# PSUM banks handed out by the plan, and the order of stages searched anew, in a convolution, attention and expert kernel

## The chip, the cores and the metric

The kernel runs on one core of a Trainium2 chip. TensorE (PE) multiplies into PSUM, which has eight banks of 128 x 512 fp32; VectorE (DVE) and ScalarE (ACT) read the banks, GpSimd (POOL) works on SBUF and issues indirect DMAs, SyncE (SP) issues the other DMAs. The metric is the device time of one execution in microseconds (us).

## The reference, cut to what matters

```python
# x: (8, 128, 16, 16), eight images of 256 positions and 128 channels
h = group_norm(x)                                   # 32 groups
q, k, v = conv1x1(h, wq), conv1x1(h, wk), conv1x1(h, wv)
x = x + conv1x1(softmax(q.T @ k * 128 ** -0.5) @ v, wp)      # per image
t = x as tokens                                     # (8, 256, 128)
t = t + attention(layer_norm(t))                    # 8 heads of 16, per image
g = layer_norm(t) @ Wg                              # 8 experts, the top 2 by token
t = t + sum over the top 2 of weight * (silu(n @ W[e]) * (n @ V[e])) @ W2[e]     # n = layer_norm(t)
```

All of it is fp32 by meaning. Most products are made of three fp32r products of a high and a low part, which is why so many steps split a tile in two.

## The kernel before

The eight images are worked in four pairs, p = 0 to 3. The work of a pair is cut into small stages, each of which runs on several engines in turn: for score stage S(u) of one head, PE multiplies into a bank, DVE takes the row maximum, ACT the exponential; stage R(u) lets DVE take a reciprocal and POOL scale; stage T(u) transposes the result on PE and ACT copies it to SBUF. There are 16 units u in a pair. The stages form six lists:

- conv: the first block (norm, q, k, v, S0, S1, R0, R1, T0, T1, AV, proj) and the layer norm ahead of the attention (split1, mean1, var1, root1, diag1, bc1)
- pre: the products q0 to k3 and v of the attention, nine on PE; for q and k, ACT makes a masked copy (L762) and DVE the final one (L1043), both from the bank
- score: S and R; turn: T; mix: AV(0) to AV(3), and Wo after each two
- post: the second layer norm and the routing (mean2, var2, xrows, gate, pick, rank, rows, cols, table, gates). Here xrows transposes the tokens for ACT to scale and store, gate makes the logits, rank counts each token's place, rows (DVE) and cols (POOL) make blocks of zeros and ones, and table multiplies them into a table of slots.

Two more lists hold preparations: Z, the splits of the attention weights on DVE, and W0 to W4, the early expert weights (SP loads, ACT makes the high part, DVE the low part by `split`, L1139 and L1142). W5 to W7 follow the plan at fixed places.

`plan()` orders the stages when the program is built. It keeps one queue for each pair of an engine and a list, with written-down durations, and takes again and again the stage with the least `begin - LEADS[list][pair]`. Each engine then executes its stages in that order, and waits on semaphores where data is not there. `begin` takes account of a PE stage's bank: a list has its fixed banks (`BANKS`) and uses them in turn, so a stage waits until the reader of the stage before it in that bank is done. In the run `free()` makes the same wait on PE. The last pair's post stages alternate between bank 7 and the bank of pre. After the bank's wait PE issues the stage's keep-up matmuls (`keep_up`, L1246: products of a constant tile, for TensorE's clock) into the same bank, and then waits for the stage's data.

After the plan, DVE lays out the expert tiles (`lay_out_tiles`, within the last table stage), PE turns the slots (L1412), DVE makes the row lists, POOL gathers rows, and 39 tiles of 128 rows run through their experts with fixed uses of all eight banks. The combine ends the kernel.

Of the kernel before, what the change touches and what calls it, by code (L numbers as in the profile page):

```python
# [12 lines left out]
NP = BATCH // PAIR  # L13
# [6 lines left out]
TT = TP // 128  # L20
# [3 lines left out]
HT = HEADS * HD * STACK // 128  # L24
# [47 lines left out]
for _k in range(2):  # L72
# [4 lines left out]
LISTS = dict(conv={**CONV, **LN1}, pre=PRE, score=SCORE, turn=TURN, mix=MIX, post=POST)  # L77
# [4 lines left out]
HOPS = dict(pe=0.24, act=0.19, dve=0.16, pool=0.15, sync=0.1)  # L82
# [1 line left out]
KEEP_UP_TIME = 0.226  # L84
P_BUFS = 4

BANKS = dict(score=(0, 1), turn=(2,), mix=(3,), conv=(4, 5), pre=(6,), post=(7,))


TOPK = 2  # L90
# [23 lines left out]

LEADS = dict(post=(-0.29, 0.06, -0.04, 3.33), weights=(0, 0, 0, -0.15), prepare=(-0.61, 0, 0, 0), mix=(-0.13, -0.18, 0.14, -0.07),
             turn=(0.44, 0.1, 0.18, 0.35), score=(-0.08, 0.07, 0.08, 0.14), pre=(0.18, 0.06, 0.27, 0.06), conv=(0.64, 0.22, 0.13, 0.17))

# [13 lines left out]
RINGS = {name: [(p, s) for p, s in in_order(name) if "pe" in stages[s][0]] for name, stages in LISTS.items()}  # L135


def bank_number(name, n):

    if name == "post" and RINGS[name][n][0] == NP - 1:  # L140
        return (BANKS["post"] + BANKS["pre"])[n % 2]
    return BANKS[name][n % len(BANKS[name])]


def user_before(name, p, s):

    n = RINGS[name].index((p, s))
    same = [k for k in range(n) if bank_number(name, k) == bank_number(name, n)]
    if same:
        return RINGS[name][same[-1]]  # L150
    return None


def list_of(s):

    kind = s.rstrip("0123456789")
    return {"S": "score", "R": "score", "T": "turn", "AV": "mix", "Wo": "mix"}.get(
        kind, "post" if s in POST else "conv" if s in LN1 else "pre")


def plan():
# [6 lines left out]
    for name, stages in LISTS.items():  # L168
        for p, s in in_order(name):
# [22 lines left out]
            for engine, length in engines.items():  # L192
                more = []
                if engine == "pe":

                    user = user_before(name, p, s)
                    if user:
                        q, user = user
                        more.append((name, q, user, list(stages[user][0])[-1]))
                g = UNITS * p + int(s[1:]) if name in ("score", "turn") else 0  # L200
                if s[0] == "S" and name == "score" and engine == "act" and g >= P_BUFS:
                    more.append(("turn", (g - P_BUFS) // UNITS, f"T{(g - P_BUFS) % UNITS}", "pe"))
# [26 lines left out]
    for n in range(PREPARE):  # L229
        put("dve", "prepare", 0, f"Z{n}", 1.3, [("conv", 0, "normhi", "dve")])  # L230
    done, free_at, order = {}, {}, []
    while any(queues.values()):
        best = None
        for (engine, name), queue in queues.items():
            if queue and all(x in done for x in queue[0][2]):
                key, length, needs = queue[0]
                kept = KEEP_UP_TIME * KEEP_UP.get((key[1], key[2]), 0) * (engine == "pe")
                begin = max([free_at.get(engine, 0) + kept]
                            + [done[x] + HOPS[x[3]] + SAME * (x[3] == engine) for x in needs])
                rank = (begin - LEADS[name][key[1]], key[1])  # L240
                if best is None or rank < best[0]:
                    best = rank, engine, name, begin
        _, engine, name, begin = best
        key, length, _ = queues[engine, name].pop(0)
        done[key] = free_at[engine] = begin + length
        order.append((begin, engine, name, key[1], key[2]))
    return sorted(order)


PLAN = plan()  # L250


def build(nc, x, gn_w, gn_b, wq0, bq0, wk0, bk0, wv0, bv0, wp0, bp0,
# [4 lines left out]
    with ctx:  # L258
# [177 lines left out]
        def bank_of(p, s, name=None):  # L436

            name = name or list_of(s)
            return bank[bank_number(name, RINGS[name].index((p, s)))]

        def stage_done(eng, p, s, name=None):

# [3 lines left out]

        gate_bank, lin_bank, ht_bank = bank[0:2], bank[2:4], bank[4:6]
        x_bank, y_bank = bank[6], bank[7]

        def raw_of(e):  # L450

# [399 lines left out]
        def _(dve):  # L851
# [294 lines left out]
            def tlink(ins):  # L1146

                count[0] += 1
                ins.then_inc(tiles_chain, 1)
                dve.wait_ge(tiles_chain, count[0])  # L1150
# [24 lines left out]


            dve.wait_ge(slots_turned, 1)
            tlink(v.tensor_scalar(out_row[:], bank[3][:, 0:TILES], float(ROWS), None, ALU.add))
            v.tensor_scalar(in_row[:], out_row[:], 1, None, ALU.logical_shift_right).then_inc(slots_ready, 1)
            for e in range(EARLY, E):  # L1180
                split(e)
# [52 lines left out]
        def _(pe):  # L1234
# [8 lines left out]
            def keep_up(o, count):  # L1243

                for _ in range(count):
                    m.matmul(o[:], idle_x[:, 0:128], idle_x[:], start=True, stop=True)  # L1246
# [19 lines left out]

            def free(name, p, s):

                before_ = user_before(name, p, s)
                if before_:  # L1270
                    q, user = before_
                    sem_, per, value = (l0_read if name == "conv" and user in CONV else l1_read)(user)
                    pe.wait_ge(sem_, per * q + value)
                elif bank_of(p, s, name) is bank[BANKS["pre"][0]] and name == "post":
                    pe.wait_ge(l1_qk, 2 * HT * NP)

            def l0(p, s):
                free("conv", p, s)
# [128 lines left out]


            pe.wait_ge(rows_ready, 1)
            keep_up(bank[4], 2)  # L1410
            pe.wait_ge(l1_table, NP)
            m.matmul(bank[3][:, 0:TILES], slot_table[:], row_of_tile[:], start=True, stop=True).then_inc(slots_turned, 1)  # L1412

            def turn(n):

# [92 lines left out]
```

## Time and profile before

| what | value |
|---|---|
| three runs | 426.51, 426.61 and 428.63 us, median 426.61 |
| profiled execution | 426.69 us, of it 424.9 us from the first to the last instruction |
| PE, DVE, ACT, POOL busy | 86%, 72%, 57%, 50% of the span |
| mean granted clock of TensorE | 0.936 of full speed (2.4 GHz) |
| planned stages, up to the last pair's last Wo | 18 to 253 us |
| last pair's routing, layout, last weight splits | 253 to 290.5 us |
| expert tiles | 290.9 to 403 us |
| combine and store | to 424.9 us |

Busy time counts an instruction from its start to its end; of matmuls the end is modelled. A timeline row gives start, length, engine, line and operation, and in brackets how long the engine was idle before and whose semaphore ended that. PEld is TensorE's weight load, which runs ahead of the matmuls. Some matmul records can be missing. In stretches PEclk is the granted clock as a share of full speed, so 0.50 is the lower of its two levels, 1.2 GHz.

### The profile page before, as it was taken

To read this page: it belongs to the slowest core of one execution; us is meant where nothing else is said; L and a number is where in the kernel's file an instruction comes from. 1 tells how busy PE (TensorE), PEld (TensorE's weight loads), DVE (VectorE), ACT (ScalarE), POOL (GpSimd) and SP (SyncE) were. 2 spreads that over 40 slices of the span, in tenths; PEclk is the share of its full clock that TensorE was granted. 3 is DMA by queue.
4 is the path that set the end of the run, shared out by engine and by line. 5 is a ranking of instruction groups with operands and counts; after the bars stand their busy time and mean duration, and the time that the engine had idled before them with its cause. 6 is when DMAs were issued, how large, how long until landed. Compare 5 with 4: busy or idle time off the path is not lost.

```text
span 424.9 us, 7449 instructions
## 1 busy us (share of the span) xinstructions
PE 366.4 (86%) x2252; PEld 265.6 (63%) x2277; DVE 306.7 (72%) x848; ACT 241.2 (57%) x631; POOL 211.9 (50%) x233
## 2 busy tenths in 40 slices
PE   6758779999999899999989768867999999999924
PEld 2344546676766665667656535334888988888812
DVE  3774557876766866887777982597888888888816
ACT  1133258798598778978777842502555454454404
POOL 5131335564475544466375370156477677776320
PEclk8688999999899999999999978879999999999965
DMA  5100000000000000000500357001111111110026
GB/s 132 27 3 2 0 0 2 1 2 2 0 2 0 2 1 27 2 1 2 149 26 1 100 150 223 25 0 37 30 49 43 38 46 40 46 41 23 18 78 220
DMA packets 19446, 16.89 MB, mean 40 GB/s; under 512 B 4778, under 2 KB 16306, under 8 KB 19408
## 3 DMA queue, kind: packets, MB, share of 16 engines
q1 hardware_dynamic: 16912, 12.21, 9.7%
q0 software_dynamic: 2496, 4.21, 3.3%
q8 instruction: 20, 0.33, 0.3%
q14 instruction: 18, 0.15, 0.1%
HBM read 12.66 MB, written 4.65 MB: 41 GB/s over the span
## 4 chain that ended last, share of the span: by engine, by line
PE 50%; DVE 26%; ACT 12%; issue 5%; DMA 3%; POOL 2%; SPq 0%; ACTq 0%; POOLq 0%; DVEq 0%
PE bank L1239 8%; PE bank L1240 6%; PE bank L1241 6%; PE bank L1462 6%; PE bank L1246 5%; ACT p L772 5%; PE bank L1453 4%; PE bank L1330 3%; DVE nmax L1054 3%; PE bank L1464 2%; DVE wf L1139 2%; PE bank L1364 2%; PE bank L1373 2%; ACT neg_hi L762 2%; ACT pt L782 2%
## 5 line engine op out<-in xcount | busy, mean ns | idle before, releaser
L664 POOL TENSOR_TENSOR p<-p,rinv 128x512 f32<-128x512 f32 x64 | 66.5, 1042 | 63.4 <-DVE rinv L1060 63.3
L1246 PE MATMUL bank<-idle_x 128*128 128x512 bf16 x229 | 77.4, 445 | 10.9 <-ACT pt L782 3.9
L772 ACT ACTIVATE p<-bank,nmax 128x256 f32<-128x256 f32 x128 | 60.2, 483 | 9.5 <-DVE nmax L1054 8.9
L1246 PEld LDWEIGHTS bank<-idle_x 128*128 128x128 bf16 x254 | 25.2, 111 | 49.5 <-issue 18.9
L681 POOL DMA_INDIRECT ys_dram<-diag,out_row x39 | 39.5, 1013 | 29.9 <-PE bank L1419 19.4
L674 POOL DMA_INDIRECT ln<-xs_dram,in_row x39 | 41.0, 1051 | 18.0 <-issue 11.3
L833 ACT ACTIVATE p<-bank 128x512 f32<-128x512 f32 x39 | 23.3, 599 | 42.0 <-PE bank L1241 42.0
L782 ACT COPY pt<-bank 128x512 f32<-128x512 f32 x64 | 38.2, 597 | 10.3 <-PE bank L1330 9.9
L1054 DVE TENSOR_REDUCE nmax<-bank 128x2 f32<-128x512 f32 x64 | 43.0, 672 | 0.8 <-PE bank L1364 0.8
L1330 PE MATMUL bank<-ident,p 128*128 128x128 f32 x256 | 39.2, 276 | 2.7 <-issue 1.4
L1193 DVE SCALAR_TENSOR_TENSOR p<-p,bank 128x512 f32<-128x512 f32 x39 | 26.8, 688 | 19.7 <-ACT p L833 19.6
L1330 PEld LDWEIGHTS bank<-ident,p 128*128 128x128 f32 x256 | 31.8, 143 | 7.8 <-POOL p L664 1.3
L1239 PE MATMUL bank<-wf,neg_hi 128*128 x78 | 33.0, 423 | 2.4 <-DVE neg_hi L1186 2.3
L1364 PE MATMUL bank<-wf 64*128 64x256 f32 x128 | 30.5, 329 | 1.6 <-ACT p L772 0.8
L1240 PE MATMUL bank<-wf,neg_hi 128*128 x78 | 30.9, 396 | 0.0
L1241 PE MATMUL bank<-wf,neg_hi 128*128 x78 | 30.7, 394 | 0.0
L1043 DVE SCALAR_TENSOR_TENSOR wf<-bank,bqk,neg_hi 128x512 fp32r<-128x512 f32 x32 | 24.0, 749 | 8.7 <-ACT neg_hi L762 8.4
L1364 PEld LDWEIGHTS bank<-wf 64*128 64x128 f32 x128 | 18.0, 184 | 16.1 <-issue 11.7
L772 ACT ACTIVATION_READ_ACCUMULATOR p<-bank,nmax 128x1 f32 x128 | 27.1, 212 | 0.0
L1060 DVE RECIPROCAL rinv<-sum 128x2 f32<-128x2 f32 x64 | 10.4, 162 | 22.4 <-ACT p L772 22.1
L826 ACT CAST neg_hi<-bank 128x128 fp32r<-128x128 f32 x39 | 10.4, 266 | 25.3 <-PE bank L1419 25.3
L1462 PE MATMUL bank<-wf,t_hi 128*128 x80 | 21.1, 340 | 0.7 <-DVE diag L1215 0.7
(270 smaller groups left out, 951.9 us busy)
## 6 DMA issues: line engine op xcount, KB each, us to landing
pt<-ys_dram SPq DMA_DIRECT2D x4, 512.0 KB, 5.4
stream<-in_x SPq DMA_DIRECT2D x4, 256.0 KB, 3.4
xs_dram<-w_raw SPq DMA_DIRECT2D x4, 256.0 KB, 2.6
p<-in_L_ffn_W SPq DMA_DIRECT2D x4, 256.0 KB, 4.7
pt<-in_L_ffn_W SPq DMA_DIRECT2D x4, 256.0 KB, 3.9
out<-stream SPq DMA_DIRECT2D x4, 256.0 KB, 2.2
xc<-in_L_ffn_W SPq DMA_DIRECT2D x3, 256.0 KB, 2.7
sq<-in_L_ffn_V SPq DMA_DIRECT2D x3, 256.0 KB, 3.1
```

The lines of the kernel that those rows point to most:

```text
L664: g.tensor_tensor(out=p1[:, u % P_BUFS], in0=p1[:, u % P_BUFS], op=ALU.mult, in1=rinv1[:, u, :].unsqueeze(2).to_broadcast([128, KT, HW])). ...
L674: g.indirect_dma_start(x_tok[:, n % XBUFS], None, xs_dram, bass.IndirectOffsetOnAxis(ap=in_row[:, n:n + 1], axis=0), bounds_check=TOK - 1, ...
L772: a.activation(p1[:, u % P_BUFS, q], sc[:, q], ACT.Exp, bias=nmax1[:, u, q:q + 1], accum_out=sum1[:, u, q:q + 1]).then_inc(l1_exp, 1)
L782: a.copy(pt1[:, k % 2, :, j, :], bank_of(p, s)[:].rearrange("p (k q) -> p k q", k=KT)).then_inc(l1_pt, 1)
L1054: v.tensor_reduce(nmax1[:, u], bank_of(p, s)[:].rearrange("p (q k) -> p q k", q=KT), AX.X, ALU.max, negate=True).then_inc(l1_max, 1)
L1239: m.matmul(out_, l_hi, r_hi, start=start, stop=False)
L1240: m.matmul(out_, l_hi, r_lo, start=False, stop=False)
L1241: return m.matmul(out_, l_lo, r_hi, start=False, stop=stop)
L1246: m.matmul(o[:], idle_x[:, 0:128], idle_x[:], start=True, stop=True)
L1330: i = m.transpose(o[:, at:at + 128], p1[:, u % P_BUFS, q, k * 128:(k + 1) * 128], ident[:])
L1364: i = m.matmul(o[:, q * HW:(q + 1) * HW], qk_st[p % 2][rows, 0, t, at:at + 128], qk_st[p % 2][rows, 1, t, b * HW:(b + 1) * HW], start=True ...
L1462: m.matmul(y_bank[:, 0:2 * C], f_hi[n % 2][:, at], w[:, c].rearrange("p w d -> p (w d)"), start=c == 0, stop=False)
```

## The change

A list no longer has banks of its own. `HOLDS` says how many banks a list may hold at once in the plan's arithmetic: turn and pre two (before: one each), the others as before; together ten, more than there are. For each PE stage the plan takes, of the eight banks, the one that comes free first by its own times, notes it in `BANKS`, and notes in `USERS` which stage held it before. `free()` waits for the reader of that stage, of whichever list. A bank's reader is now named by `reader()`: DVE for v, gate, mean and bc, else the last engine of the stage. All `LEADS` are new. The product that turns the slots, and two keep-up matmuls before it, take a bank that the last table and xrows do not hold, and PE waits for the last xrows before the first expert tile.

```diff
-BANKS = dict(score=(0, 1), turn=(2,), mix=(3,), conv=(4, 5), pre=(6,), post=(7,))
+HOLDS = dict(score=2, turn=2, mix=1, conv=2, pre=2, post=1)
-LEADS = dict(post=(-0.29, 0.06, -0.04, 3.33), weights=(0, 0, 0, -0.15), prepare=(-0.61, 0, 0, 0), mix=(-0.13, -0.18, 0.14, -0.07),
-             turn=(0.44, 0.1, 0.18, 0.35), score=(-0.08, 0.07, 0.08, 0.14), pre=(0.18, 0.06, 0.27, 0.06), conv=(0.64, 0.22, 0.13, 0.17))
+LEADS = dict(post=(0.442, -0.008, -0.057, 19.669), weights=(0.0, 0.0, 0.0, -0.687), prepare=(-2.207, 0.0, 0.0, 0.0), mix=(0.746, 0.84, -0.012, 0.232),
+             turn=(1.074, 0.603, 0.183, 0.247), score=(1.203, 0.571, 0.366, 0.41), pre=(0.942, 0.466, 0.496, 0.138), conv=(-0.75, 1.583, 0.8, 0.436))
...
 def user_before(name, p, s):
     n = RINGS[name].index((p, s))
-    same = [k for k in range(n) if bank_number(name, k) == bank_number(name, n)]
-    if same:
-        return RINGS[name][same[-1]]
-    return None
+    held = 2 if name == "post" and p == NP - 1 else HOLDS[name]
+    return RINGS[name][n - held] if n >= held else None
...
+def reader(name, p, s):
+    kind = s.rstrip("0123456789")
+    return name, p, s, "dve" if kind in ("v", "gate", "mean", "bc") else list(LISTS[name][s][0])[-1]
...
+                taken = []
+                if engine == "pe":
+                    freed = sorted((done[holder[n][1]] + HOPS[holder[n][1][3]], n) if n in holder else (0, n)
+                                   for n in range(8) if n not in holder or holder[n][1] in done)
+                    taken = freed[:1]
+                    if not taken:
+                        continue
+                    begin = max(begin, taken[-1][0])
...
+        for n in taken:
+            users[key[:3]] = holder[n][0] if n in holder else None
+            banks[key[:3]] = n
+            holder[n] = key[:3], reader(*key[:3])
...
             def free(name, p, s):
-                before_ = user_before(name, p, s)
-                if before_:
-                    q, user = before_
-                    sem_, per, value = (l0_read if name == "conv" and user in CONV else l1_read)(user)
+                if USERS[name, p, s]:
+                    held, q, user = USERS[name, p, s]
+                    sem_, per, value = (l0_read if held == "conv" and user in CONV else l1_read)(user)
                     pe.wait_ge(sem_, per * q + value)
-                elif bank_of(p, s, name) is bank[BANKS["pre"][0]] and name == "post":
-                    pe.wait_ge(l1_qk, 2 * HT * NP)
...
             pe.wait_ge(rows_ready, 1)
-            keep_up(bank[4], 2)
+            keep_up(slots_bank, 2)
             pe.wait_ge(l1_table, NP)
-            m.matmul(bank[3][:, 0:TILES], slot_table[:], row_of_tile[:], start=True, stop=True).then_inc(slots_turned, 1)
+            m.matmul(slots_bank[:, 0:TILES], slot_table[:], row_of_tile[:], start=True, stop=True).then_inc(slots_turned, 1)
+            pe.wait_ge(l1_xs, TT * NP)
```

## Rows read from the trace of the kernel before

**Rows 1.** The page, part 1: busy us, share of the span, instructions.
```profile
PE 366.4 (86%) x2252; PEld 265.6 (63%) x2277; DVE 306.7 (72%) x848; ACT 241.2 (57%) x631; POOL 211.9 (50%) x233
```

**Rows 2.** The page, part 4: the chain that ended last, by engine.
```profile
PE 50%; DVE 26%; ACT 12%; issue 5%; DMA 3%; POOL 2%; SPq 0%; ACTq 0%; POOLq 0%; DVEq 0%
```

**Rows 3.** Stretches: length, busy us of PE, PEld, DVE, ACT, POOL; PEclk; DMA.
```profile
55.00:108.00 53.00, 48.17 (x298) 34.43 (x302) 37.26 (x90) 42.95 (x117) 26.01 (x24) 0.99 0.01 1
108.00:157.00 49.00, 46.59 (x308) 33.62 (x313) 35.23 (x89) 38.98 (x111) 26.17 (x25) 0.97 0.00 1
157.00:208.00 51.00, 47.83 (x346) 33.55 (x356) 38.59 (x131) 43.35 (x133) 28.29 (x31) 1.00 0.04 10
240.00:253.00 13.00, 7.89 (x66) 5.25 (x67) 12.62 (x35) 6.98 (x17) 8.59 (x10) 0.91 0.43 123
```

**Rows 4.** Waits of the whole span: total us, times, longest us.
```profile
PEld bank L1246 <- ACT pt L782: 7.8, 14, 1.2
...
PE bank L1246 <- ACT pt L782: 3.9, 7, 1.0
...
PE bank L1330 <- POOL p L664: 1.1, 3, 0.5
```

**Rows 5.** Timeline of PE, 54 to 92: start, us, instruction, [idle before].
```profile
60.15 1.04 PE L1246 MATMUL bank<-idle_x 128*128 128x512 bf16 x4 [0.70 <-DVE wf L1043]
...
66.37 0.33 PE L1239 MATMUL bank<-wv_hi,wf 128*128 128x128 f32 x1 [0.39 <-DVE wf L1043]
...
71.78 0.50 PE L1239 MATMUL bank<-wf,wqk_hi 128*128 128x512 f32 x1 [0.22 <-DVE wf L1043]
```

**Rows 6.** Chain that ended last, 55 to 108: start, us, what.
```profile
58.53 0.79 ACT neg_hi L762
...
59.34 0.76 DVE wf L1043
```

**Rows 7.** Timeline of PE, 247 to 293.
```profile
258.76 1.89 PE L1246 MATMUL bank<-idle_x 128*128 128x512 bf16 x8 [0.61 <-DVE slot_table L1131]
...
264.37 0.95 PE L1384 MATMUL bank<-wg_sb,xc 128*128 128x8 f32 x8
267.51 4.67 PE L1246 MATMUL bank<-idle_x 128*128 128x512 bf16 x13 [2.18 <-ACT w_raw L798]
272.04 0.37 PE L1392 MATMUL bank<-chosen,before_r 128*128 128x40 f32 x1
...
280.92 0.70 PE L1402 MATMUL bank<-o_hi,neg_hi 128*128 128x128 f32 x4 [3.30 <-POOL o_lo L659]
281.42 1.06 PE L1402 MATMUL bank<-o_lo,neg_hi 128*128 128x128 f32 x4
```

**Rows 8.** Stretches in the last pair's tail, columns as in rows 3.
```profile
265.30:267.50 2.20, 0.03 (x1) 0.00 (x0) 1.89 (x19) 1.19 (x6) 0.00 (x0) 1.00 0.00 0
269.00:270.50 1.50, 1.50 (x5) 0.61 (x4) 0.00 (x0) 1.50 (x4) 0.00 (x0) 0.50 0.15 44
```

**Rows 9.** Timeline of DVE, 250 to 293.
```profile
268.35 0.19 DVE L1092 TENSOR_TENSOR chosen<-gw 128x32 fp32r<-128x32 f32 x1
...
277.17 0.68 DVE L1139 TENSOR_TENSOR wf<-xc,wf 128x512 fp32r<-128x512 f32 x1
...
279.07 0.15 DVE L1154 TENSOR_TENSOR counts<-next_slot,region 128x8 f32<-128x8 f32 x1
...
283.00 0.24 DVE L1171 TENSOR_SCALAR row_of_tile<-tile_row,iota_part 128x39 f32<-128x39 f32 x1
...
283.96 0.17 DVE L1099 COPY gates<-gd 128x8 f32<-128x8 f32 x1
284.66 0.20 DVE L1178 TENSOR_SCALAR out_row<-bank 128x39 int32<-128x39 f32 x1 [0.53 <-PE bank L1412]
...
289.80 0.68 DVE L1142 TENSOR_TENSOR wf<-p,wf 128x512 fp32r<-128x512 f32 x1
```

**Rows 10.** Timeline of POOL, 240 to 293.
```profile
277.38 3.39 POOL L659 TENSOR_SCALAR o_lo<-iota_col,slot_at 128x128 fp32r<-128x128 f32 x4
```

More of the change, by code:

```diff
@@ L135 @@
 RINGS = {name: [(p, s) for p, s in in_order(name) if "pe" in stages[s][0]] for name, stages in LISTS.items()}
[L138 to L142, printed above, removed]
 def user_before(name, p, s):
     n = RINGS[name].index((p, s))
-    same = [k for k in range(n) if bank_number(name, k) == bank_number(name, n)]
-    if same:
-        return RINGS[name][same[-1]]
-    return None
+    held = 2 if name == "post" and p == NP - 1 else HOLDS[name]
+    return RINGS[name][n - held] if n >= held else None
 def list_of(s):
@@ L198, in plan @@
                         q, user = user
-                        more.append((name, q, user, list(stages[user][0])[-1]))
+                        more.append(reader(name, q, user))
                 g = UNITS * p + int(s[1:]) if name in ("score", "turn") else 0
@@ L231, in plan @@
     done, free_at, order = {}, {}, []
+    holder, banks, users = {}, {}, {}
     while any(queues.values()):
@@ L239, in plan @@
                             + [done[x] + HOPS[x[3]] + SAME * (x[3] == engine) for x in needs])
+                taken = []
[6 more added lines that the diff above has]
+                    begin = max(begin, taken[-1][0])
                 rank = (begin - LEADS[name][key[1]], key[1])
                 if best is None or rank < best[0]:
-                    best = rank, engine, name, begin
-        _, engine, name, begin = best
+                    best = rank, engine, name, begin, [n for _, n in taken]
+        _, engine, name, begin, taken = best
         key, length, _ = queues[engine, name].pop(0)
         done[key] = free_at[engine] = begin + length
+        for n in taken:
+            users[key[:3]] = holder[n][0] if n in holder else None
+            banks[key[:3]] = n
+            holder[n] = key[:3], reader(*key[:3])
         order.append((begin, engine, name, key[1], key[2]))
-    return sorted(order)
-PLAN = plan()
+    return sorted(order), banks, users
+PLAN, BANKS, USERS = plan()
 def build(nc, x, gn_w, gn_b, wq0, bq0, wk0, bk0, wv0, bv0, wp0, bp0,
@@ L438, in bank_of @@
             name = name or list_of(s)
-            return bank[bank_number(name, RINGS[name].index((p, s)))]
+            return bank[BANKS[name, p, s]]
         def stage_done(eng, p, s, name=None):
@@ L448, in build @@
         x_bank, y_bank = bank[6], bank[7]
+        slots_bank = next(b for n, b in enumerate(bank) if n not in (BANKS["post", NP - 1, "table"], BANKS["post", NP - 1, "xrows"]))
         def raw_of(e):
@@ L1177, in _ @@
             dve.wait_ge(slots_turned, 1)
-            tlink(v.tensor_scalar(out_row[:], bank[3][:, 0:TILES], float(ROWS), None, ALU.add))
+            tlink(v.tensor_scalar(out_row[:], slots_bank[:, 0:TILES], float(ROWS), None, ALU.add))
             v.tensor_scalar(in_row[:], out_row[:], 1, None, ALU.logical_shift_right).then_inc(slots_ready, 1)
```

## The prediction, written before the change was run

> **What bounds the kernel now.** I read the busy shares first. PE has the largest, 86% [rows 1], but that is a mean over a planned part (to about 284 us), an expert loop that the change leaves alone, and a combine at the end. The chain that ended last is half PE, a quarter DVE, an eighth ACT [rows 2], so no engine is the bound throughout. The stretches say where it changes [rows 3]. While pairs overlap (55 to 208 us) PE is busy 48.17 of 53, 46.59 of 49 and 47.83 of 51 us: 10.4 us idle in 153. At the end of the last pair (240 to 253 us) PE is busy 7.89 of 13 and DVE 12.62: there DVE's queue sets the pace and PE's waits are mostly its shadow.
>
> Then the waits, as the edit is about them [rows 4]. A stage on PE first waits for its bank, then issues its keep-up matmuls into that bank, then waits for data. So a bank wait shows as a wait of L1246 or of a stage's first matmul for whoever read the bank last. For the transpose stages (one bank) this is L1246 for ACT's copy L782: 3.9 us on the array, 7.8 on its weight loads, which run ahead. That is small beside 427 us; a gain must come from places where a bank wait lies on the chain. I find three.
>
> **The change, part by part.** The profiled execution took 426.69 us (span 424.9, 1.8 around it), 0.1 above the median of 426.61; the sum goes against 426.69. The edit adds and removes no computing instruction and no DMA: it changes for whom PE waits, which bank it writes, and the order of the stages on each queue.
>
> **Ramp, q and k of the first pair.** All q, k and v stages share one bank, so each begins after the previous one was read by ACT (0.79) and DVE (0.76) [rows 6]. Between 55 and 78 us the chain makes this detour; PE is visibly idle for it 0.70, 0.39 and 0.22 us [rows 5]. With two banks the next product runs during the detour. Lower bound: the visible idle, 1.3 us. Upper bound: three whole detours, 3 x 1.55 = 4.65. What is late next is ACT, which must copy each product anyway, and PE has only 4.8 us idle in the whole stretch [rows 3]; I take 2.0, near the lower end.
>
> **Transposes.** Two banks let the keep-up matmul and the transposes of T(u+1) run while ACT still copies T(u). At most the 3.9 us of array idle [rows 4] come back; nothing does where DVE is the pace (240 to 253 us) or the probabilities from POOL come last. I take 1.5. The lists mix and post keep one bank, score and conv two, in the plan's arithmetic; on the chip PE waits only for the last reader of the physical bank that the plan names, the one free longest. So a hold of one no longer makes PE wait in the run. I give that no gain of its own.
>
> **Tail of the last pair, rank.** In the old ring xrows(3) and rank(3) have the same bank, so the keep-up matmuls of rank, 14 by the code, wait for ACT's reading of xrows. PE is idle 2.18 us after gate ends at 264.37 + 0.95 = 265.3; the 13 recorded then take 4.67 us and rank begins at 272.04 [rows 7]. The granted clock is 1.00 up to 267.5 and 0.50 from 269 [rows 8]: half speed. Rank's data, `chosen`, was ready at 268.35 + 0.19 = 268.54 [rows 9], so keep-up matmuls alone hold it. With a bank free for long they follow gate at once. At the full-speed pace (8 in 1.89 us at 258.76 [rows 7]) 14 take 3.3 us and end at 268.6, when the data is there. Gain 272.04 - 268.65 = 3.4 us. If the clock still falls, at 0.36 each they end at 270.3: lower bound 1.7. Everything behind is a serial chain (DVE ranks, POOL and DVE blocks, table, layout, splits), so it all moves. I take 3.4.
>
> The Trainium skill (TensorE: Matmul & The Clock Gate, section A second HAM failure mode: psum-queue depth-cycling) says that cycling through banks, with small idles between groups of matmuls, made the clock swing between its two levels in one kernel. That speaks against handing banks round; here clock 1.00 held over 157 to 208 us with lists already rotating [rows 3], and the one fall that I use stands behind an idle that a fixed bank caused.
>
> **Tail, mean.** mean2(3) waits 0.61 us for the bank of table(2) [rows 7]; gone: 0.6.
>
> **Tail, DVE.** The lead of the last post list goes from 3.33 to 19.669, that of the weights from -0.15 to -0.687. So where both can run, the plan puts the split of weight 4 behind the last table instead of ahead of the layout of the tiles. Now it stands from 277.17 to 279.07, 1.9 us, ahead of the layout, which ends at 283.24 [rows 9]. From there DVE copies the table and makes the gates (to 284.13, 0.9 us), idles 0.53 while the slots turn on PE, and runs without a gap from 284.66 to 290.48, 5.8 us, to the end of the last split, just ahead of the first expert product [rows 9]. Moved, the split shortens none of this and opens a gap: the layout would end at 281.3, but the table needs POOL's blocks (until 280.77 [rows 10]) and its own matmuls, from 280.92 to about 282.5 [rows 7]. So DVE idles 1.2 us, and 282.5 + 0.9 + 1.9 + 5.8 = 291.1 against 290.5: the new gap is longer than the 0.53 that it saves. Net loss about 0.7; the slots have turned by then. Bounds: -1.9 if the split lands in a gap of DVE earlier; +2.6 if weight 3 is pushed back too (1.9 more). I take +0.7.
>
> **Order searched anew.** No row prices an order. Its gain is at most the rest of PE's idle in the overlapped pairs, 10.4 - 2.0 = 8.4 us; its loss is the rival below. I take 0.
>
> **Added waits.** The wait for xrows ahead of the first expert transpose is over: ACT finished before PE resumed at 267.5, more than 20 us early. A bank now passes between lists, so PE can wait for a reader of another list with everything behind it on PE. A pair has 65 PE stages by the code, one per 0.78 us of 51 us; a bank held some 2.5 us (0.9 product and 1.6 detour) means about three of eight in use, so the longest free one has been free for microseconds. Cost 0, unless a reader is later than planned by that much.
>
> Sum: -2.0 - 1.5 - 3.4 - 0.6 + 0.7 = -6.8; 426.69 - 6.8 = 419.9 us.
>
> **Rivals.**
> (1) The bank waits were cover. ACT and DVE read the same products in the same queues, so what PE gains waits for them. For it: DVE's 12.62 of 13 us [rows 3]. Against it: the rank step, whose data lay ready. With ramp and transposes at nothing, rank at 1.7, mean 0.6 and weight 3 pushed back as well (+2.6), 426.7 - 2.3 + 2.6 = 427.0 us: no change. The Trainium skill (TensorE: Matmul & The Clock Gate, section HAM oscillation — how this bites in real kernels) reports a kernel where double-buffering PSUM gave no further gain, 126.6 to 125.5 us. Chance 0.15.
>
> (2) Slower: transposes placed too early. With one bank T(u+1) could not stand close behind T(u); with two, the plan may set it there by a POOL time of 1.0 us. Where POOL's product is late, PE stands at T(u+1), with the next scores queued behind it, and DVE's maximum, ACT's exponential and POOL wait for those. Before, this wait is 1.1 us in 3 times, 0.37 each [rows 4]. The gain of 6.8 is gone at 0.106 us for each of the 64 units, and it is slower by over 0.5% from 0.14. If every second unit waits 0.37, that adds 11.8 to the forecast: 431.7 us. Against it: POOL is busy only half the span [rows 1], and banks freed earlier give it more lead. Chance 0.12.
>
> (3) PE runs ahead and then stands longer, and the clock falls in the overlapped pairs. 10 us of its work at half speed cost 10 us more: 429.9 us. Against it: a clock of 0.97 to 1.00 over 55 to 208 us, and the keep-up matmuls stay. Chance 0.03.
>
> **How the numbers follow.** The forecast, a gain over 0.5% (2.1 us, about what a measurement of this kernel can tell from no change), has 0.70: 419.9 us, from 412.2 (transposes at 3.9, ramp at 4.65, the split in a gap, 426.69 - 14.5) to 424.5. Rival 1 is the 0.15 of no change. Rivals 2 and 3 make 0.15 slower. The range 412 to 428 takes in rival 1 and leaves out the two slow ones and a search that found over 14 us.
>
> **What would show it.** Ramp: the waits of L1239 and L1246 for DVE L1043 gone before 78 us, and the second pair's scores sooner. Transposes: no wait of L1246 for L782. Rank: its 14 keep-up matmuls right behind gate, at about 0.23 us each, and rank within 0.2 us of `chosen`. DVE tail: the split of weight 4 behind the gates, and a gap of about 1.2 us ahead of the copy of the table. The prediction is wrong if waits for POOL L664 at the transposes grow past 5 us, if the clock of a middle stretch falls under 0.95, or if the planned part is shorter and the tail longer by as much.

## The result, and the profile after

The changed kernel takes 411.94 us (median; 411.19 to 416.47) against 426.56 for the kernel before: a ratio of 0.9671 [0.9604, 0.9739], 14.6 us less. The forecast was 419.9 with a range from 412.0; the gain is a little over twice the one foretold. The execution that was profiled is the longest of its five, 416.47 us (span 414.6); the others took 411.2 to 412.2. Executions in which a kernel ran over 1.5% above its fastest, at a lower clock, are left out of the ratios.

The page, part 1 of the changed kernel, answers to [rows 1], and its part 4 to [rows 2]: PE's share is one point higher, and the chain leaves ACT (12 to 8%) and DVE for PE, issue and POOL.

```profile
PE 362.6 (87%) x2254; PEld 268.4 (65%) x2277; DVE 310.0 (75%) x848; ACT 239.4 (58%) x631; POOL 210.4 (51%) x233
```

```profile
PE 52%; DVE 24%; ACT 8%; issue 8%; POOL 4%; DMA 3%; SPq 1%; POOLq 0%; ACTq 0%; DVEq 0%
```

The same three stretches of the overlapped pairs as the first three of [rows 3] (length, then busy us of PE, PEld, DVE, ACT, POOL, the granted clock, DMA):

```profile
55.00:108.00 53.00, 50.07 (x343) 35.97 (x346) 39.46 (x90) 45.31 (x128) 28.50 (x28) 1.00 0.01 2
108.00:157.00 49.00, 45.39 (x280) 33.95 (x285) 39.21 (x123) 35.74 (x100) 25.07 (x28) 0.90 0.02 7
157.00:208.00 51.00, 45.75 (x311) 33.99 (x319) 41.36 (x128) 39.03 (x122) 31.65 (x34) 0.97 0.12 37
```

More of DVE's work lies in each than in [rows 3], and the clock falls to 0.90 in the middle one, where it was 0.97. Of the waits of [rows 4] those of keep-up matmuls (now L1259) for ACT's copy (now L795) are gone from the array. The wait for POOL's probabilities at the transposes (now L1340) has grown from 1.1 to 2.4 us (total us, times, longest us):

```profile
PE bank L1340 <- POOL p L677: 2.4, 4, 1.3
```

The tail, which answers to [rows 7], on PE (start, us, instruction, idle before it):

```profile
250.10 2.60 PE L1259 MATMUL bank<-idle_x 128*128 128x512 bf16 x8 [0.24 <-POOL o_lo L672]
...
253.38 2.12 PE L1259 MATMUL bank<-idle_x 128*128 128x512 bf16 x9
...
259.22 0.95 PE L1394 MATMUL bank<-wg_sb,xc 128*128 128x8 f32 x8
260.25 2.97 PE L1259 MATMUL bank<-idle_x 128*128 128x512 bf16 x13
263.43 0.29 PE L1402 MATMUL bank<-chosen,before_r 128*128 128x40 f32 x1 [0.22 <-DVE chosen L1105]
...
271.52 0.64 PE L1412 MATMUL bank<-o_hi,neg_hi 128*128 128x128 f32 x4 [2.58 <-POOL o_lo L672]
...
280.50 0.49 PE L1252 MATMUL bank<-wf,neg_hi 128*128 x1 [1.13 <-DVE neg_hi L1199]
```

The recorded keep-up matmuls of rank start right behind gate, 2.97 us for 13, which is 0.23 each, at full clock (stretch, columns as above), and PE is then idle 0.22 us until `chosen` (now L1105, done at 263.19 + 0.19 = 263.38) lets rank go at 263.43:

```profile
260.30:263.20 2.90, 2.90 (x13) 1.11 (x12) 2.49 (x22) 2.05 (x7) 0.00 (x0) 1.00 0.01 2
```

DVE, which answers to [rows 9]. The split of weight 4 (L1152, L1155) stands at 250.45, straight behind DVE's part of the last Wo at 250.06, and neither ahead of the layout nor behind the last table:

```profile
250.06 0.47 DVE L1083 SCALAR_TENSOR_TENSOR stream<-bank,cols,stream 128x256 f32<-128x256 f32 x1
250.45 0.68 DVE L1152 TENSOR_TENSOR wf<-xc,wf 128x512 fp32r<-128x512 f32 x1
251.05 0.68 DVE L1152 TENSOR_TENSOR wf<-sq,wf 128x512 fp32r<-128x512 f32 x1
251.65 1.76 DVE L1155 TENSOR_TENSOR wf<-ln,wf 128x512 fp32r<-128x512 f32 x1
...
263.19 0.19 DVE L1105 TENSOR_TENSOR chosen<-gw 128x32 fp32r<-128x32 f32 x1
...
273.06 0.29 DVE L1144 TENSOR_TENSOR slot_table<-slot_table,bank 128x128 f32<-128x128 f32 x1 [0.28 <-PE bank L1412]
...
274.22 0.20 DVE L1191 TENSOR_SCALAR out_row<-bank 128x39 int32<-128x39 f32 x1 [0.18 <-PE bank L1422]
...
279.37 0.68 DVE L1155 TENSOR_TENSOR wf<-p,wf 128x512 fp32r<-128x512 f32 x1
```

So the gain has three places. Since profiled executions differ, I take the places from a second profile of the same instructions in the same banks (the first experiment, 412.88 us): the last Wo read by DVE 253.25 to 247.11, the way from there to rank 18.8 to 11.9, from rank to the first expert product 18.9 to 17.2. That is -6.1, -6.9 and -1.7, together -14.8 from 290.94 to 276.17 us. Behind it, in the expert loop and the combine, this profile is 0.9 us longer (134.8 against 134.0 to the end of the span).

### The profile page after: what moved, and what is told of

Its sections match the earlier page's. It is cut to its first block, busy times and chain, and to the rows that moved or that the text cites. A ratio compares the mean times of both kernels' runs of the same rounds, so it can differ in the third digit from the quotient of the medians.

```text
span 414.6 us, 7454 instructions
## 1 busy us (share of the span) xinstructions
PE 362.6 (87%) x2254; PEld 268.4 (65%) x2277; DVE 310.0 (75%) x848; ACT 239.4 (58%) x631; POOL 210.4 (51%) x233
## 4 chain that ended last, share of the span: by engine, by line
PE 52%; DVE 24%; ACT 8%; issue 8%; POOL 4%; DMA 3%; SPq 1%; POOLq 0%; ACTq 0%; DVEq 0%
PE bank L1252 9%; PE bank L1254 7%; PE bank L1253 7%; PE bank L1473 6%; PE bank L1464 4%; PE bank L1259 3%; DVE nmax L1067 3%; PE bank L1340 3%; PE bank L1374 3%; ACT p L785 3%; PE bank L1475 2%; DVE wf L1056 2%; PE bank L1383 2%; DVE wf L1152 2%; DMA pt<-ys_dram 1%
## 5 line engine op out<-in xcount | busy, mean ns | idle before, releaser
L1259 PE MATMUL bank<-idle_x 128*128 128x512 bf16 x231 | 73.6, 421 | 2.0 <-POOL idle_x L597 1.4
L1259 PEld LDWEIGHTS bank<-idle_x 128*128 128x128 bf16 x254 | 25.6, 109 | 30.1 <-issue 15.2
L1340 PE MATMUL bank<-ident,p 128*128 128x128 f32 x256 | 39.7, 279 | 3.8 <-POOL p L677 2.4
L1340 PEld LDWEIGHTS bank<-ident,p 128*128 128x128 f32 x256 | 32.1, 144 | 11.1 <-POOL p L677 4.9
L795 ACT COPY pt<-bank 128x512 f32<-128x512 f32 x64 | 36.5, 601 | 4.8 <-PE bank L1340 4.6
L1374 PE MATMUL bank<-wf 64*128 64x256 f32 x128 | 29.0, 337 | 3.2 <-DVE wf L1056 2.8
L839 ACT CAST neg_hi<-bank 128x128 fp32r<-128x128 f32 x39 | 10.4, 266 | 19.9 <-PE bank L1430 19.9
```

The lines of the kernel that those rows point to most:

```text
L1340: i = m.transpose(o[:, at:at + 128], p1[:, u % P_BUFS, q, k * 128:(k + 1) * 128], ident[:])
L1374: i = m.matmul(o[:, q * HW:(q + 1) * HW], qk_st[p % 2][rows, 0, t, at:at + 128], qk_st[p % 2][rows, 1, t, b * HW:(b + 1) * HW], start=True ...
```

## Experiments

All times are medians. The kernel before read 426.55 us beside the first four, 425.27 beside the next four, 425.89 and 425.9 beside the rest. "Ahead of the last Wo" means the time from the span's start to DVE's part of the last Wo. "Rank" and "first expert product" are the starts of these on PE.

| kernel | order | banks | ratio to before | last Wo | rank | first expert product |
|---|---|---|---|---|---|---|
| before | old | fixed | 1 | 253.25 | 272.04 | 290.94 |
| after_again | new | handed out | 0.9686 [0.9658, 0.9713] | 247.11 | 258.98 | 276.17 |
| old_any | old | handed out | 0.986 [0.9823, 0.9897] | 252.91 | 266.51 | 285.32 |
| rank_only | old | fixed but for rank | 0.99 [0.9868, 0.9932] | 252.74 | 267.39 | 286.20 |
| split_back | new, one split moved | handed out | 0.9715 [0.9689, 0.9741] | 250.22 | 262.07 | 280.88 |
| fixed_searched | searched for fixed banks | fixed | 1.0003 [0.9966, 1.0041] | 253.95 | 270.79 | 289.69 |
| early_conv | another new one | handed out | 0.9743 [0.9714, 0.9772] | 248.85 | 259.60 | 278.41 |
| keep_more | new, more keep-ups | handed out | 0.9706 [0.9674, 0.9739] | 250.63 | 262.49 | 279.42 |
| one_pre | new | q, k, v in one bank | 1.1028 [1.099, 1.1065] | 303.66 | 315.50 | 333.01 |
| one_each | searched, holds of 1 | handed out | 0.9764 [0.9713, 0.9816] | 246.03 | 262.20 | 281.11 |
| two_turn | searched, turn 2, pre 1 | handed out | 0.9683 [0.9637, 0.9729] | 244.92 | 258.47 | 275.21 |
| two_pre | searched, turn 1, pre 2 | handed out | 0.9731 [0.9687, 0.9775] | 249.77 | 260.50 | 277.68 |
| one_each_fixed | that of one_each | fixed | 1.0091 [1.006, 1.0121] | 256.69 | 273.76 | 292.67 |

**after_again and old_any: banks without the order.** The plan makes the order, and a second function hands out the banks, to the one free longest; with the new leads this gives the changed kernel again, with the old leads and the old rules of the plan the order of before, on every engine.

```diff
+def hand_out(order, done, allowed):
+    holder, banks, users = {}, {}, {}
+    for _, engine, name, p, s in order:
+        if engine == "pe":
+            _, n = min((done[holder[n][1]] + HOPS[holder[n][1][3]], n) if n in holder else (0, n)
+                       for n in allowed(name, p, s))
+            users[name, p, s] = holder[n][0] if n in holder else None
+            banks[name, p, s] = n
+            holder[n] = (name, p, s), reader(name, p, s)
+    return banks, users
+def allowed(name, p, s):
+    return range(8)
```

> The changed kernel once more: its order and its banks, written out in two steps. The profiled execution of the changed kernel took 416.5 us where four others took 411.2 to 412.2, with a granted clock of 0.94 against 0.95 to 0.96. Theory 1 (the 4.5 us are the clock of single executions, in the overlapped pairs): about 412.0 us, and a stretch of 125 to 150 us with more than the 0.80 of that profile. Theory 2 (the order itself lowers the clock there): 0.80 again in that stretch, whatever the time.

> The order of the kernel before, unchanged on every engine, with the banks handed out afterwards by the changed rule (the one free longest). Theory 1 (mostly the new order gives the gain; the banks alone give what the prediction priced, rank 3.4, mean 0.6, ramp and transposes 3.5 at most): 418 to 423 us. Theory 2 (the waits for banks are the gain, the order only goes with them): 411 to 415 us.

Measured: 412.79 and 421.12 us. For after_again the first theory holds: the stretch from 125 to 150 us has a clock of 0.94 where the first profile has 0.80, and the profile is 3.6 us shorter. For old_any it holds too. The banks alone bring 1.4%, and in this profile all of it behind the last Wo: 252.91 against 253.25 ahead of it. First the ramp, in the kernel before and then in old_any:

```profile
55.00:78.00 23.00, 20.41 (x115) 14.60 (x115) 15.46 (x38) 17.32 (x43) 7.69 (x7) 1.00 0.00 1
```

```profile
55.00:78.00 23.00, 21.48 (x116) 15.73 (x114) 15.31 (x38) 17.06 (x43) 7.66 (x7) 0.93 0.00 1
```

The three waits for DVE of [rows 5] are gone: on the ramp PE is idle 1.5 us and not 2.6. But its busy time is 1.07 us longer at a granted clock of 0.93 where it was 1.00, and DVE's part of the third pair's proj starts at 99.31 us where it started at 99.34: the ramp gave nothing. Behind the ramp old_any gets ahead. DVE's part of the second Wo of the third pair starts at 208.58 us where it started at 211.47. From there to the first Wo of the last pair, before and then old_any:

```profile
211.47:238.00 26.53, 23.81 (x160) 15.47 (x163) 20.74 (x65) 20.47 (x64) 16.15 (x20) 1.00 0.08 25
```

```profile
208.58:237.67 29.09, 26.84 (x164) 17.03 (x163) 20.73 (x65) 20.29 (x64) 16.12 (x20) 0.88 0.09 29
```

The same work of DVE, ACT and POOL takes 2.6 us longer, with PE busy 3.0 us longer at a clock of 0.88 where it was 1.00; rank_only, which has the old banks up to here, takes 26.50 us at 1.00. So in this profile the 2.9 us that the free banks had given were lost again where the clock fell. Other executions lose less: the four of old_any with a mean clock of 0.938 to 0.941 took 421.0 to 421.3 us, the two at 0.945 and 0.946 took 419.0 and 417.1.

In the tail the banks work in the old order too. Timeline of PE in old_any, where the keep-ups of mean (256.45) wait for nothing, and rank for `chosen` alone:

```profile
252.55 3.22 PE L1274 MATMUL bank<-idle_x 128*128 128x512 bf16 x9
...
256.45 2.12 PE L1274 MATMUL bank<-idle_x 128*128 128x512 bf16 x9
...
263.10 3.18 PE L1274 MATMUL bank<-idle_x 128*128 128x512 bf16 x14
266.51 0.29 PE L1417 MATMUL bank<-chosen,before_r 128*128 128x40 f32 x1 [0.23 <-DVE chosen L1120]
```

**rank_only: one stage in another bank.** The kernel before, with rank of the last pair in conv's first bank. It also waits for the reading of xrows behind the slots' matmul, where that wait costs nothing.

```diff
+ring_bank = bank_number
+def bank_number(name, n):
+    return BANKS["conv"][0] if (name, RINGS[name][n]) == ("post", (NP - 1, "rank")) else ring_bank(name, n)
```

> The kernel before with one stage's bank changed: the last rank takes bank 4, so its keep-up matmuls don't wait for the reading of xrows. Theory 1 (that wait and the fall of the clock behind it are on the chain): 3.4 us less, 423.2 us, and 13 keep-up matmuls of 0.23 us each. Theory 2 (what comes after has slack: loads, gathers, late splits): within 1 us of 426.6.

Measured: 422.69 us, ratio 0.99, as the first theory had it (423.2). From the last Wo to rank 14.65 us and not 18.8. Of these 4.1 us, 3.45 are that one stage's bank: from gate to rank 7.67 us before (264.37 to 272.04) and 4.22 now. The other 0.7 lie ahead of gate, where both kernels have the same order and banks. PE in rank_only:

```profile
263.17 0.95 PE L1392 MATMUL bank<-wg_sb,xc 128*128 128x8 f32 x8
263.98 3.18 PE L1254 MATMUL bank<-idle_x 128*128 128x512 bf16 x14
267.39 0.29 PE L1400 MATMUL bank<-chosen,before_r 128*128 128x40 f32 x1 [0.23 <-DVE chosen L1100]
```

All 14 keep-ups are recorded here, 3.18 us. Old_any's 13.6 us from last Wo to rank are 1.05 less than this, all ahead of gate. The mean stage's bank is only a part of that: PE's wait for it, 0.38 us in rank_only, is gone, and the nine keep-ups behind the last Wo take 3.22 us where they took 3.62.

**split_back: the split of weight 4 put back.** The changed kernel; DVE's split of W4 is moved to stand ahead of the layout again.

```diff
+_w4 = [n for n, x in enumerate(PLAN) if x[1:] == ("dve", "weights", NP - 1, "W4")][0]
+_at = [n for n, x in enumerate(PLAN) if x[1:] == ("dve", "post", NP - 1, "table")][0]
+PLAN.insert(_at - 1, PLAN.pop(_w4))
```

> The changed kernel with the split of weight 4 on DVE put back where it stood, ahead of the layout of the tiles. Theory 1 (its 1.9 us there are on the chain, as DVE runs nearly without a gap to the first expert product): 1.6 to 1.9 us more than the changed kernel, 413.7. Theory 2 (the wait for the table covers it, as the prediction had it): 0 to 1 us more.

Measured: 413.77 us, 1.0 more than after_again, at the edge between the two theories, and the intervals overlap; the profile is plainer than the time. Rank to first expert product is 18.8 us again, as before the change, and not 17.2. DVE in split_back:

```profile
267.11 0.68 DVE L1155 TENSOR_TENSOR wf<-xc,wf 128x512 fp32r<-128x512 f32 x1
267.72 0.68 DVE L1155 TENSOR_TENSOR wf<-sq,wf 128x512 fp32r<-128x512 f32 x1
268.32 0.77 DVE L1158 TENSOR_TENSOR wf<-ln,wf 128x512 fp32r<-128x512 f32 x1
...
274.60 0.20 DVE L1194 TENSOR_SCALAR out_row<-bank 128x39 int32<-128x39 f32 x1 [0.52 <-PE bank L1425]
...
279.74 0.69 DVE L1158 TENSOR_TENSOR wf<-p,wf 128x512 fp32r<-128x512 f32 x1
```

The split stands at 267.11 to 269.09, and the idle 0.5 us for the slots is back, as in [rows 9].

**fixed_searched: the search without the banks.** The kernel before with leads searched anew; the plan's own length falls from 258.1 to 256.7.

```diff
-LEADS = dict(post=(-0.29, 0.06, -0.04, 3.33), weights=(0, 0, 0, -0.15), prepare=(-0.61, 0, 0, 0), mix=(-0.13, -0.18, 0.14, -0.07),
-             turn=(0.44, 0.1, 0.18, 0.35), score=(-0.08, 0.07, 0.08, 0.14), pre=(0.18, 0.06, 0.27, 0.06), conv=(0.64, 0.22, 0.13, 0.17))
+LEADS = dict(post=(-0.608, -0.485, -0.582, -0.312), weights=(0, 0, 0, -1.686), prepare=(-2.337, 0, 0, 0), mix=(0.172, -0.37, -0.339, -0.435),
+             turn=(0.3, -0.231, -0.192, -0.295), score=(0.243, -0.257, -0.415, -0.445), pre=(0.573, 0.203, -0.601, -0.354), conv=(-0.949, 0.613, 0.321, -0.111))
```

> The kernel before with its fixed banks, only the leads searched anew (some 14,000 sets of leads by the plan's own length, which goes from 258.1 to 256.7 us; with the changed bank rule it is 249.6). Theory 1 (an order this good needs the room that a second bank for transposes and for pre gives): 423 to 426 us. Theory 2 (the old leads were just poor, and the search is what gives): 414 to 419 us.

Measured: 425.70 us, no change. A longer search might find more; what this one found in the plan's arithmetic, 1.4 us, didn't reach the chip.

**early_conv: is it one feature of the order?** The new order holds the last pair's first block back (DVE's part of its proj starts at 171.5 us in after_again, at 134.3 before). Other leads under the changed rule put it at 126.7.

```diff
+LEADS = dict(post=(-0.118, -0.185, -0.01, 1.47), weights=(0, 0, 0, -0.532), prepare=(-6.345, 0, 0, 0), mix=(0.274, 0.123, -0.114, -0.033),
+             turn=(0.236, 0.294, -0.22, 0.062), score=(0.067, 0.162, 0.064, 0.286), pre=(0.169, 0.182, 0.061, -0.263), conv=(-4.965, 0.043, 0.294, 0.404))
```

> The changed kernel with other leads: the best set found in which the first block of the last pair is planned as early as before (its proj at 109 us by the plan, 154 in the changed kernel, 119 before; plan's length 250.6 against 249.6). Theory 1 (what the order gives is the room for many orders, none of its features): within 3 us of the changed kernel, 410 to 415 us. Theory 2 (the gain comes from holding back the last pairs' first block as filler for PE): 417 to 421 us, near the old order with free banks.

Measured: 414.69 us, a ratio of 0.9743 against 0.9686, as the first theory had it. Most of the gain is there without the late block.

**keep_more: does the clock cost the rest?** The changed order with more keep-up matmuls ahead of stages where the clock had fallen. The page counts 2308 matmuls, 31 more than in after_again and not the 22 of the expectation: 26 by the edit, and 5 as the name S0 also stands for a stage of the first block.

```diff
+KEEP_UP.update({(0, "bc1"): 10, (0, "var2"): 4, (2, "var1"): 4, (1, "AV0"): 6, (3, "S0"): 6})
```

> The changed kernel, same order and banks, with 22 more keep-up matmuls of 0.23 us ahead of five stages behind which the granted clock fell to 0.50 in its profiles (bc1 and var2 of the first pair, AV0 of the second, var1 of the third, S0 of the last; about 12 us at half speed in all). Theory 1 (PE at half speed is on the chain there): the falls go, 2 to 4 us less than the changed kernel, 409 us. Theory 2 (others are late there anyway, or the added matmuls cost what the clock gives): within 1.5 us of 412.5.

Measured: 412.67 us, as after_again; the gain of the first theory didn't come. Three stretches of the changed kernel, and then the same of keep_more:

```profile
40.00:65.00 25.00, 21.61 (x117) 15.98 (x118) 15.90 (x38) 11.74 (x28) 8.08 (x8) 0.93 0.00 1
115.00:140.00 25.00, 22.03 (x125) 16.70 (x127) 19.43 (x63) 18.58 (x56) 11.17 (x11) 0.80 0.04 12
140.00:165.00 25.00, 23.81 (x181) 17.53 (x184) 19.81 (x58) 20.38 (x62) 14.75 (x18) 1.00 0.01 1
```

```profile
40.00:65.00 25.00, 21.56 (x124) 15.46 (x125) 16.09 (x37) 11.59 (x26) 8.10 (x8) 1.00 0.00 1
115.00:140.00 25.00, 23.94 (x158) 17.19 (x157) 21.92 (x77) 20.37 (x58) 12.07 (x12) 0.98 0.04 12
140.00:165.00 25.00, 24.73 (x167) 17.11 (x167) 17.61 (x48) 18.50 (x57) 14.15 (x18) 0.88 0.00 1
```

The clock is back in the first two, 0.93 to 1.00 and 0.80 to 0.98, but it falls later instead, to 0.88 from 140 to 165 us, and the added matmuls take PE's time. So this run shows that these keep-ups win nothing back. It doesn't show that the falls cost nothing.

**one_pre: what the order rests on.** The changed order, with all q, k and v stages in one bank, the other seven handed out to the rest.

```diff
 def allowed(name, p, s):
-    return range(8)
+    return [6] if name == "pre" else [n for n in range(8) if n != 6]
```

> The changed kernel in its order, but all q, k and v stages of the attention write bank 6 again, and the other seven banks go to the rest by the same rule. Theory 1 (the prediction's: a second bank for pre is worth 1.3 to 4.65 us, most in the first pair): 414 to 417 us. Theory 2 (in this order q and k are spread out, so one bank is free in time): within 1 us of the changed kernel.

Measured: ratio 1.1028, which neither theory had foreseen. A wait of PE in one_pre:

```profile
PE bank L1270 <- DVE wf L1074: 34.0, 20, 3.5
```

20 waits of up to 3.5 us for DVE's read of q and k, with the next scores queued behind each. The order made for two banks is the slowest of all in one; its clock is 0.82 from 55 to 208 us, so part of the loss may be the clock's.

**one_each, two_turn, two_pre: which second bank?** The changed rule, but the plan's arithmetic lets the transposes, or q, k and v, or both, hold one bank only; the leads are searched anew for each.

```diff
-HOLDS = dict(score=2, turn=2, mix=1, conv=2, pre=2, post=1)
+HOLDS = dict(score=2, turn=1, mix=1, conv=2, pre=1, post=1)
+LEADS = dict(post=(0.386, -0.366, -0.447, -0.654), weights=(0, 0, 0, -1.685), prepare=(-5.556, 0, 0, 0), mix=(1.037, 0.162, -0.09, -0.301),
+             turn=(0.913, 0.666, 0.078, 0.052), score=(0.686, 0.447, 0.04, -0.155), pre=(1.087, 0.609, 0.115, -0.024), conv=(-4.188, 0.776, 0.722, 0.086))
...
+HOLDS = dict(score=2, turn=2, mix=1, conv=2, pre=1, post=1)
+LEADS = dict(post=(-0.272, -0.207, -0.168, 13.647), weights=(0, 0, 0, -0.628), prepare=(-8.04, 0, 0, 0), mix=(0.092, 0.094, -0.185, 0.037),
+             turn=(0.149, -0.289, -0.066, 0.204), score=(0.012, 0.044, -0.072, 0.094), pre=(0.307, -0.016, -0.255, -0.14), conv=(-6.763, 0.054, 0.114, 0.076))
...
+HOLDS = dict(score=2, turn=1, mix=1, conv=2, pre=2, post=1)
+LEADS = dict(post=(1.307, 0.358, 0.268, 33.784), weights=(0.0, 0.0, 0.0, -0.248), prepare=(-4.789, 0.0, 0.0, 0.0), mix=(1.094, 0.946, 0.445, -0.033),
+             turn=(1.442, 1.035, 0.607, 0.463), score=(1.239, 1.021, 0.775, 0.399), pre=(1.111, 1.098, 0.755, 0.247), conv=(-3.196, 1.754, 1.213, 1.151))
```

> The changed rule (any bank, the one free longest), but the plan lets the transposes and pre hold one bank each, as before; leads searched anew for that (plan's length 255.6 us; old order with free banks 258.1, changed kernel 249.6). Theory 1 (the room comes from the second bank of these two lists): 417 to 420 us, near the 421.1 of the old order with free banks. Theory 2 (the room comes from any list taking any bank): 412 to 415 us.

> As one_each, but the transposes may hold two banks and pre one, leads searched anew (plan's length 252.1 us). Theory 1 (it is the transposes' second bank): 413 to 416 us. Theory 2 (it is the second bank of pre): 417 to 420 us.

> As one_each, but pre may hold two banks and the transposes one, leads searched anew (plan's length 251.9 us). Theory 1 (it is the transposes' second bank): 417 to 420 us. Theory 2 (it is the second bank of pre, which the chain of the first pair waits for): 413 to 416 us.

Measured: 416.02, 412.46 and 414.54 us. One_each lies between its two theories, and the other two are both fast, so the second bank of neither list alone carries the gain. The holds are a small matter: with one each the last Wo is read at 246.03 us, earlier than in the changed kernel, and most of what one_each lacks is in the tail (16.2 us from last Wo to rank). That raised the sharper question, since one_each obeys the same holds as the fixed banks do.

**one_each_fixed: the same order in fixed banks.**

```diff
+FIXED = dict(score=(0, 1), turn=(2,), mix=(3,), conv=(4, 5), pre=(6,), post=(7,))
 def allowed(name, p, s):
-    return range(8)
+    if name == "post" and p == NP - 1:
+        return [(FIXED["post"] + FIXED["pre"])[RINGS[name].index((p, s)) % 2]]
+    return [FIXED[name][RINGS[name].index((p, s)) % len(FIXED[name])]]
```

> The order of one_each, instruction for instruction on every engine, but each list in the fixed banks of the kernel before (that order was planned with one bank for q, k and v, one for the transposes and so on, so it can run in them). one_each read 416.0 us with its last Wo at 246.0 us; fixed_searched, planned to nearly the same length (256.7 against 255.6 in the plan's arithmetic), read 425.7 with its last Wo at 253.95. Theory A, the order alone carries the gain ahead of the last Wo: the last Wo stays at 246 to 248 us, and only the tail gives back what its banks earned (rank about 4.1, mean about 1.0): 420 to 422 us. Theory B, the order is worth nothing without banks that are free when the chip runs late against the plan: the last Wo goes back to 252 to 254 us, and with the tail the time is 425 to 428. Rival C, a list in one bank makes PE's queue stand as in one_pre: over 432.

Measured: 429.47 us against 416.02, and the last Wo 10.7 us later. The stretch from 36 us to the last Wo in one_each, and then in one_each_fixed:

```profile
36.00:246.03 210.03, 191.13 (x1293) 133.69 (x1294) 156.52 (x461) 158.77 (x455) 111.60 (x115) 0.98 0.05 16
```

```profile
36.00:256.69 220.69, 193.71 (x1277) 134.04 (x1296) 158.59 (x462) 160.34 (x456) 111.75 (x115) 0.98 0.05 15
```

PE's recorded idle time goes from 18.9 to 27.0 us, its busy time from 191.1 to 193.7, at a clock of 0.98 in both. In one_each_fixed 19 of 1296 matmuls aren't recorded (1 of 1294 in one_each), so some of that idle time isn't idle. The wait of its keep-up matmuls:

```profile
PE bank L1282 <- ACT pt L818: 7.0, 12, 1.5
```

A keep-up matmul of a transpose stage (the helper's line is L1282 here) stands 12 times for ACT's copy of the transpose before, 7.0 us; one_each has no such wait of a keep-up. So the order alone doesn't carry the gain, and the loss is more than the second theory's: 256.7 and 429.5 lie past its 254 and 428. Its reason, banks that are free when the chip runs late against the plan, isn't shown by itself; these waits are.

Four kernels now make a table: old order 1 (fixed) and 0.986 (handed out); the order of one_each 1.0091 and 0.9764. The banks are worth 1.4% in the old order and 3.2% in one planned with them (0.9764 / 1.0091); that order is worth +0.9% in the old banks and -1.0% in the new.

## Why the prediction was wrong, point by point

**The step that failed** is "Order searched anew ... I take 0", with its neighbour, "a hold of one no longer makes PE wait in the run. I give that no gain of its own". Order and banks were priced apart and added. They don't add: from old_any to after_again, the same rule of banks with the other order, is 421.12 to 412.79, -8.3 us (even the fastest execution of old_any, 417.1, is 4.3 above the 412.79), while a search with fixed banks gave nothing (fixed_searched), and the one new order that can run in fixed banks lost 3.6 us there (one_each_fixed). A figure was at hand: the plan's own length falls from 258.1 to 249.6 us with the changed rule and leads, 8.5. It is a rough one, as one_each (255.6) and fixed_searched (256.7) are close by it and 9.7 us apart on the chip.

The bound that I had for the order, 8.4 us of PE's idle time in the overlapped pairs, was the wrong place to look. The profile before lacks 19 matmul records in these stretches, so its 10.4 us are too many: rank_only, in the same order and banks and with all records, has 8.1. And the new order leaves that idle time as it was, 8.6 us. From 55 to 208 us, and from there to the last Wo, rank_only and then after_again:

```profile
55.00:208.00 153.00, 144.90 (x971) 101.05 (x971) 112.62 (x314) 125.48 (x361) 81.10 (x81) 1.00 0.02 5
208.00:252.74 44.74, 37.51 (x255) 23.82 (x255) 38.13 (x130) 31.46 (x93) 26.25 (x31) 0.95 0.28 85
```

```profile
55.00:208.00 153.00, 144.44 (x961) 104.98 (x961) 121.44 (x344) 121.67 (x353) 85.84 (x88) 0.97 0.05 15
208.00:247.11 39.11, 35.36 (x265) 22.75 (x264) 30.50 (x96) 33.49 (x97) 20.09 (x22) 1.00 0.24 68
```

What moved is work of DVE and POOL: DVE does 8.8 us more of it between 55 and 208 us and 7.6 less behind, where [rows 3] had DVE as the pace, and the rest takes 39.1 us and not 44.7. Part of it is the second pair's routing, whose slot table DVE writes at 205.3 us and not at 222.9. That this move is the cause is read from the rows; no run tests it alone.

**Ramp -2.0 and transposes -1.5: as terms of the banks, 0.3 at the last Wo.** The waits went, as foretold. The ramp gave nothing (99.31 against 99.34 us); behind it the free banks gave 2.9 us by 208.58, and 2.6 were lost again up to 237.67. Rival 1, that the bank waits were cover, was right in its result here, but not for its reason: the loss stands where the clock is 0.88, with no more work on DVE or ACT than before (20.7 and 20.3 us busy). The Trainium skill (TensorE: Matmul & The Clock Gate, section A second HAM failure mode: psum-queue depth-cycling), which I had set aside by the clock of 1.00 in one stretch, fits that row: with banks cycled and small idles between groups, the clock swings, and the throughput suffers. In the new order it swings too (0.90 over 108 to 157 us).

**Rank -3.4:** it held, -3.45 by rank_only from gate to rank; its 14 keep-ups run at 0.23 us each right behind gate. **Mean -0.6:** the wait went; ahead of gate old_any has 1.05 us less than rank_only, of which 0.4 are the quicker keep-ups behind the last Wo.

**The rest of the tail up to rank**, -2.4 of -6.9, I had no term for: 0.7 between before and rank_only, and 1.7 between old_any and after_again. Of the latter 1.1 us are the nine keep-ups behind the last Wo (those of the third pair's table), 3.22 us in old_any (line 252.55 above) and in after_again 2.12:

```profile
246.11 2.12 PE L1276 MATMUL bank<-idle_x 128*128 128x512 bf16 x9
...
255.57 3.18 PE L1276 MATMUL bank<-idle_x 128*128 128x512 bf16 x14
258.98 0.29 PE L1419 MATMUL bank<-chosen,before_r 128*128 128x40 f32 x1 [0.23 <-DVE chosen L1122]
```

**Split of weight 4 on DVE, +0.7:** it came out near its own lower bound of -1.9. "The plan puts the split of weight 4 behind the last table" was wrong; it lies behind the last Wo at 250.45, in a gap of DVE. Rank to expert lost 1.7 us by the profile of after_again, 1.6 against split_back.

**Added waits, 0, and rival 2:** the wait for POOL's probabilities grew from 1.1 to 2.4 us, under the 5 that I had set; a loss of 1.3 us at most, and not rival 2. **Rival 3:** its mechanism came, with a middle stretch at 0.90 where I had set 0.95 as a limit, and a part of its price of 10 us. From the second Wo of the first pair to the first Wo of the second, the profile of the changed kernel takes 36.9 us (110.42 to 147.28, clock 0.86) and after_again, with the same instructions in the same banks, 34.1 (111.15 to 145.22, clock 0.90).

By these runs the sum would have been: ramp and transposes -0.3, order with banks -5.8, rank -3.45, the tail ahead of gate (mean and keep-ups) -3.5, split -1.7: -14.75 up to the first expert product.

Open: why the clock falls for longer in some executions of the same instructions. The 3 us by which the last Wo of the changed kernel's profile and that of after_again part (250.06 and 247.11) lie for the most part in the stretch just named. Open too is which stages of the new order need the free banks, beyond the transposes; early_conv and the three searches come within 4 us of each other with different orders, which makes the place of a single stage unlikely.

## What to carry to other kernels

When a change gives a planner more freedom and plans anew, price the two together: give the new order a term of its own (the planner's own length is a rough one), ask which engine's work it moves away from the stretch where that engine sets the pace, and don't add "resource alone" and "order alone". Test it with all four combinations; one order run in both sets of banks says more than a search in each. The Trainium skill (Perfetto Trace Analysis, section Optimizing Tensor Performance, Matmuls) asks that independent groups rotate through banks so that the readers of one overlap the next; here that was worth 1.4% in an order made without it, and 3.2% in one made with it.

## What the runs showed of the hardware that was not expected

In the changed kernel PE is idle 0.53 of 2 us and then 1.18 of 2 us, and the clock granted goes from 1.00 to 0.66 and to 0.50 while PE is busy without a break:

```profile
124.00:126.00 2.00, 1.47 (x11) 1.00 (x9) 1.97 (x5) 1.43 (x4) 1.30 (x2) 1.00 0.00 0
126.00:128.00 2.00, 0.82 (x16) 0.50 (x16) 1.86 (x7) 1.57 (x6) 1.04 (x2) 1.00 0.00 0
128.00:130.00 2.00, 2.00 (x12) 0.99 (x5) 0.65 (x2) 1.54 (x7) 0.95 (x1) 0.66 0.00 0
130.00:134.00 4.00, 4.00 (x16) 3.42 (x16) 2.25 (x10) 3.04 (x10) 1.04 (x1) 0.50 0.22 66
```

The fall lasts some ten microseconds here and some seven in after_again, where the same instructions run in the same banks, and this execution is 2.8 us behind after the stretch from 110 to 147 us. That 31 added keep-up matmuls shift the fall to 140 us, and win no time (412.67 against 412.79 us), was the surprise.
